# A graph network kernel: the scaling of the turned tiles on ScalarE or on VectorE

**Profile.** How to read it: one execution, slowest core, us unless ns; L and a number is a source line. 1 busy time by engine, 2 the same in 40 slices (tenths; PEclk the granted TensorE clock), 3 DMA queues, 4 the chain that set the end, 5 groups by cost and what they waited for, 6 DMA issues and landing times.

```text
span 6941.9 us, 138589 instructions
## 1 busy us (share of the span) xinstructions
PE 5446.7 (78%) x39109; PEld 4893.5 (70%) x39109; DVE 3251.5 (47%) x8891; ACT 3667.1 (53%) x8878; POOL 2715.0 (39%) x2759
## 2 busy tenths in 40 slices
PE   4555558888888888888978777777768888888887
PEld 2333348777777777777867666666658888888886
DVE  8999974444444344444434333334423433333433
ACT  1111126666565566666646666666754555555553
POOL 0000016555554555555535444444424433333432
PEclk8666679999999899999989898999978777777776
DMA  1111124444443444444443333333332322222221
GB/s 56 40 42 39 40 80 122 127 128 128 124 129 97 133 128 127 129 126 126 127 111 107 95 99 94 95 100 96 96 81 80 83 81 77 79 78 77 82 77 26
DMA packets 697448, 652.94 MB, mean 94 GB/s; under 512 B 114828, under 2 KB 601325, under 8 KB 696589
## 3 DMA queue, kind: packets, MB, share of 16 engines
q1 hardware_dynamic: 552237, 359.05, 17.7%
q0 software_dynamic: 87104, 178.43, 10.5%
q10 hardware_dynamic: 57312, 105.99, 4.8%
HBM read 533.29 MB, written 113.07 MB: 93 GB/s over the span
## 4 chain that ended last, share of the span: by engine, by line
PE 50%; DVE 14%; DVEq 13%; issue 12%; ACT 8%; DMA 1%; SPq 0%; ACTq 0%; POOL 0%; POOLq 0%
PE banks L1457 13%; DVEq L1149 9%; PE banks L1428 7%; PE banks L1467 7%; PE banks L1283 6%; PE banks L1480 5%; PE banks L1438 5%; PE banks L1445 3%; ACT t_sb L787 3%; DVE sums L1154 2%; DVE prod L928 2%; DVE src_hot L1095 1%; ACT L687 1%; DVE spill_is L1120 1%; DVEq L1154 1%
## 5 line engine op out<-in xcount | busy, mean ns | idle before, releaser
L577 POOL DMA_INDIRECT gathered<-table,rows_now x2720 | 2692.7, 990 | 3333.8 <-PE banks L1480 2201.1
L1457 PE MATMUL banks<-code_hot,t_sb 128*128 128x128 f32 x8704 | 1432.5, 315 | 488.9 <-ACT t_sb L787 488.0
L1457 PEld LDWEIGHTS banks<-code_hot,t_sb 128*128 128x128 f32 x8704 | 1234.4, 219 | 555.8 <-ACT t_sb L787 543.7
L797 ACT ACTIVATE g_sb<-banks 128x512 f32<-128x512 f32 x1088 | 1160.9, 1069 | 345.5 <-PE banks L1428 341.8
L1428 PE MATMUL banks<-src_hot,hq 98*128 98x128 f32 x8704 | 1299.1, 298 | 36.1 <-DMA hq<-h 30.6
L1154 DVE TENSOR_TENSOR sums<-sums,banks 128x16 f32 x2176 | 374.4, 172 | 2031.3 <-DVE sums L1154 1098.0
L1428 PEld LDWEIGHTS banks<-src_hot,hq 98*128 98x128 f32 x8704 | 1189.1, 212 | 44.9 <-DMA hq<-h 35.0
L787 ACT ACTIVATE t_sb<-banks,slots 128x128 f32<-128x128 f32 x3264 | 931.6, 369 | 271.6 <-PE banks L1438 98.5
L1480 PE MATMUL banks<-spill_hot,gathered 128*128 128x64 f32 x5440 | 806.9, 283 | 210.0 <-DVE sums L1145 157.6
L1480 PEld LDWEIGHTS banks<-spill_hot,gathered 128*128 128x128 f32 x5440 | 762.6, 208 | 238.5 <-DVE sums L1145 180.1
L806 ACT ACTIVATE acc_sb<-banks 128x256 f32<-128x256 f32 x1088 | 418.4, 385 | 935.7 <-PE banks L1457 935.1
(11 more groups left out here) (160 smaller groups left out, 3980.7 us busy)
## 6 DMA issues: line engine op xcount, KB each, us to landing
hq<-h SPq DMA_DIRECT2D x1088, 196.0 KB
src_line<-cell_src SPq DMA_DIRECT2D x272, 392.0 KB
table<-rows_out ACTq DMA_DIRECT2D x192, 392.0 KB
gathered<-table,rows_now POOLq DMA_INDIRECT x2720, 3.1
table<-rows_out ACTq DMA_DIRECT2D x64, 245.0 KB
h<-hrow ACTq DMA_DIRECT2D x192, 49.0 KB
res<-h SPq DMA_DIRECT2D x128, 49.0 KB
slots<-cell_slots SPq DMA_DIRECT2D x68, 64.0 KB
```

Source lines behind the costliest of these rows:

```text
L577: nc.gpsimd.indirect_dma_start(gathered[:, s, :], None, tables[layer % 2][0:NPAD * R0, :], bass.IndirectOffsetOnAxis(ap=rows_now[par][:, k ...
L797: nc.scalar.activation(to[:, u // 8, 4 * (u % 8):4 * (u % 8) + 4, :, :], g_ps[u % 2].rearrange("p (k g s) -> p k g s", k=4, s=C), ACT.Copy ...
L1457: last = nc.tensor.matmul(acc[:, at:at + CODES], t_sb[u % 2][:, a, :], code_hot[u % 2][:, a, :], start=(a % 2 == 0), stop=(a % 2 == 1))
```

**Timings so far.**

| what | value |
|---|---|
| time, median of 3 runs | 6951.91 us (6946.43 to 6963.11) |
| profiled execution: its time, its span | 6944.82 us, 6941.9 us |
| PE (TensorE matmul) busy | 5446.7 us, 78% |
| PEld (weight load) busy | 4893.5 us, 70% |
| ACT (ScalarE) busy | 3667.1 us, 53% |
| DVE (VectorE) busy | 3251.5 us, 47% |
| POOL (GpSimd) busy | 2715.0 us, 39% |
| 1400 to 2600 us: PE, ACT, DVE busy; granted clock | 1027.79, 725.39, 489.67 us; 0.94 |
| L787 `t_sb`, 3264 operations: busy, mean of one | 931.6 us, 369 ns |

**Reference program.**

```python
def _rgcn_layer(h, W, src, dst, rel, norm, activation):      # three times: relu, relu, none
    t = jnp.einsum('nd,rdo->rno', h, W)
    msg = t[rel, src] * norm
    agg = jax.ops.segment_sum(msg, dst, num_segments=N_NODES)
    ...
x = _layernorm(x + _L0_gnn_ref(x, ...))
h_all = jnp.einsum('ni,rio->rno', x, weight)                 # the gated layer
score = jax.nn.sigmoid(gate_all[src, rel] + gate_bias[rel, 0])
h = relu(segment_sum(score[:, None] * h_all[rel, src], dst) + bias)
x = _layernorm(x + h)
```

**Patch.** In the ungated layers ScalarE no longer scales the turned tiles. VectorE does, with one product of 128x512 per step whose second operand is the slots' weight, repeated along each tile. It stands behind the step's codes, and ahead of the next step's source comparison, the spill matrices and the window additions. The gated layer keeps ScalarE's four operations.

```diff
-            def keep_tiles(layer, i, par, u):
+            def keep_gated_tiles(layer, i, par, u):
                 n = step(layer, i, u)
                 act.wait_ge(t_done, n + 1)
                 wait(act, acc_done, n - 1)
-                if layer == GATED:
-                    act.wait_ge(z_ready, n + (1 - GATED * BATCHES * STEPS))
...
                 for a in range(4):
-                    scale = slot_gate[u % 2][:, a:a + 1] if layer == GATED else slots[par][:, 1, 4 * u + a:4 * u + a + 1]
                     last = nc.scalar.activation(t_sb[u % 2][:, a, :], t_ps[:, a * P:(a + 1) * P], ACT.Copy,
-                                                scale=scale)
+                                                scale=slot_gate[u % 2][:, a:a + 1])
                 last.then_inc(t_kept, 1)
...
             def body(layer, i, half, par, fin, last):        # ScalarE
-                act.wait_ge(slots_loaded[par], aux_uses(layer, i, half, par) * 16 + 16)
                 for u in range(STEPS):
...
-                    keep_tiles(layer, i, par, u)
+                    if layer == GATED:
+                        keep_gated_tiles(layer, i, par, u)
...
+            def keep_tiles(layer, i, par, u):                # VectorE
+
+                n = step(layer, i, u)
+                dve.wait_ge(t_done, n + 1)
+                nc.vector.tensor_tensor(t_sb[u % 2][:, :, :], t_ps.rearrange("p (a d) -> p a d", a=4),
+                                        slots[par][:, 1, 4 * u:4 * u + 4].unsqueeze(2).to_broadcast([P, 4, D]), ALU.mult
+                                        ).then_inc(t_kept, 1)
...
                     find_codes(layer, i, par, u)
+                    if layer < GATED:
+                        keep_tiles(layer, i, par, u)
                     if not last:
                         find_next(layer, i + 1, u, then_last)
```

More of the change, by code:

```diff
@@ L779, in keep_tiles @@
                 wait(act, acc_done, n - 1)
-                if layer == GATED:
-                    act.wait_ge(z_ready, n + (1 - GATED * BATCHES * STEPS))
-                    nc.scalar.activation(slot_gate[u % 2][:, :], z_one[u % 2][:, :], ACT.Sigmoid
-                                         ).then_inc(slot_gates_ready, 1)
-                    act.wait_ge(slot_gates_ready, n + (1 - GATED * BATCHES * STEPS))
+                act.wait_ge(z_ready, n + (1 - GATED * BATCHES * STEPS))
+                nc.scalar.activation(slot_gate[u % 2][:, :], z_one[u % 2][:, :], ACT.Sigmoid
+                                     ).then_inc(slot_gates_ready, 1)
+                act.wait_ge(slot_gates_ready, n + (1 - GATED * BATCHES * STEPS))
                 for a in range(4):
-                    scale = slot_gate[u % 2][:, a:a + 1] if layer == GATED else slots[par][:, 1, 4 * u + a:4 * u + a + 1]
                     last = nc.scalar.activation(t_sb[u % 2][:, a, :], t_ps[:, a * P:(a + 1) * P], ACT.Copy,
-                                                scale=scale)
+                                                scale=slot_gate[u % 2][:, a:a + 1])
                 last.then_inc(t_kept, 1)
```

**Predicted.** The prediction took VectorE's in-order queue to bound most ungated groups: 0.66 x 1.4 + 0.34 x 0.3 = 1.0 us over 204 groups, about +200 us, gated layer unchanged; 7,150 us, range 7,000 to 7,260.

**After the run.** Run time went up by 3.3%.

The kernel became slower: 7179.02 us (median of 4 runs, 7165.63 to 7180.62) against 6949.17 us, 1.0329 times the kernel before, 95% interval 1.0302 to 1.0357, or about +230 us. The forecast was 7,150 us, within 7,000 to 7,260. The profiled execution took 7178.28 us, with a span of 7176.5 us.

What follows compares the result with a forecast made beforehand.

Steps and rivals of the forecast that it cites:

- VectorE, busy only 40%: Ungated layers: VectorE's order already holds TensorE back in about two groups of three (94/143), although VectorE is little busy.
- the second step gets some 0.35 us shorter: Second step of a group: TensorE could go on 0.35 us earlier, the product ending near 3008.8, ScalarE at 3009.16.
- 0.7 us of shift: Second step's product holds back source comparison, spill matrices, additions and so the third step's codes, by 0.7 us.
- 0.7 us for its own product: Third step's matmuls, today right behind the codes, would also wait for that step's own product, another 0.7 us.
- 1.4: Loss in us in a group bound by VectorE's order; the second step's early start doesn't shorten that order.
- a third of the groups has slack: Ungated layers: the other third of groups, weight 0.34, has slack and loses an estimated 0.3 us.
- 1.0 us on average: Mean loss per group in the ungated layers: 0.66 x 1.4 + 0.34 x 0.3 = 1.0 us.
- The share of two thirds: Groups where TensorE waits for VectorE's spill addition: 94 of 143 in 1400:4200, weighted 0.66.
- its strongest rival: Ungated steps: shifts fit into slack, all waits for scaled tiles go (about 197 us), about 6,755 us; chance of faster 0.13.

**Why the prediction was right, and where its sum was not.**

**The main cause** is VectorE's order in the second and third step of a group. There, behind one application of the weights, VectorE has one-hot codes, a source comparison, spill matrices, four window additions and the spill addition to do before TensorE may go on with the third step. A step here is four tiles of 128x128; "first" to "fourth" are the four steps between two applications of the weights, a group. With the product on VectorE in just these two steps, and ScalarE as before in the other two, the kernel took 7313.87 us, 1.0515 times the kernel before (+359 us). With the product on VectorE in the first and fourth step only it took 6785.14 us, 0.9745 times (-170 us). The change does both, and the loss outweighs.

**That VectorE, busy only 40%, is what bounds the third step: right.** Its order is long though it is little busy, because the window additions wait for each other. In the kernel before (page of the profile, then one addition in the second step of a group):

```profile
L1154 DVE TENSOR_TENSOR sums<-sums,banks 128x16 f32 x2176 | 374.4, 172 | 2031.3 <-DVE sums L1154 1098.0
3010.67 0.17 DVE L1154 TENSOR_TENSOR sums<-sums,banks 128x16 f32 x1 [0.75 <-DVE sums L1154]
```

An addition of 0.17 us starts 0.75 us behind the end of the one before it, so four of them take about 3.7 us of the queue. The forecast was that the second step gets some 0.35 us shorter and the third some 1.75 us longer (0.7 us of shift, 0.7 us for its own product, 0.35 us given back). Measured from sum matmuls to sum matmuls, in the means of the three ungated layers, the second got 0.34, 0.29 and 0.28 us shorter and the third 1.46, 1.52 and 1.32 us longer. The product takes 685 ns, but from the codes' start to the product's it is 3016.37 - 3015.77 = 0.60 us: two instructions in a row overlap here, and the product adds 0.6 us to the queue. Two of them make 1.2 us per group, where the forecast took 1.4. The Trainium skill, VectorE: DVE Perf Modes, section on the TRN2 errata, has (N + 151)/0.96 ns for an f32 tensor_tensor addition, 691 ns for 512 elements; the product, a multiplication of the same size, agrees within 1% with its 685 ns.

**That a third of the groups has slack, so 1.0 us on average: the term that was mis-sized.** The order's part (the third step's growth less the second's gain) is 1.12, 1.23 and 1.04 us per group in the three layers, (1.12 + 1.23 + 1.04) x 67 = 227 us instead of 204. There is hardly any slack. The share of two thirds came from counting one kind of wait (94 times in 143 groups, for the spill addition) over a stretch that mixes layers. In the first two layers most groups have it, and in the third the same order of VectorE shows under another name, the normed row. These waits in the first two layers, before (us in total, times, longest):

```profile
PE banks L1480 <- DVE sums L1145: 157.1, 107, 2.3
...
PE banks L1480 <- issue: 38.4, 24, 2.0
```

and after:

```profile
PE banks L1488 <- DVE sums L1151: 279.5, 113, 2.9
...
PE banks L1488 <- issue: 53.8, 26, 2.7
```

The rows are not one wait per group (113 + 26 = 139 is more than the 136 groups). Counted group by group in the traces, TensorE sat idle over 0.3 us ahead of the third step's spill sums in 120 of the 136 groups before, 88% where the forecast took two thirds, and in 134 after. The third layer's wait for the normed row went from 151.8 to 213.1 us.

**TensorE's clock: not foreseen, and a part of the loss.** Behind the longer wait, 2.5 us instead of 1.4 us, the granted clock falls from the 2.4 GHz level to the 1.2 GHz level in most groups of the first two layers, and matmuls between the third and the fourth step run at half speed: that stretch took 5.0 us instead of 3.4 us in 68% of these groups, where it was 24% before. Their granted clock went from 0.94 to 0.90, and the stretch got 0.84 and 0.76 us longer on average, (0.84 + 0.76) x 67 = 107 us. TensorE's idle time in it accounts for only 0.12 and 0.08 us of that. That this is the clock and no other wait was shown by adding work: six matmuls of constants in this wait, in the first two layers, brought the clock back to 0.94 and 0.93 and the time from 7179.02 to 7104.25 us, with the time from second to third step unchanged (6.63 and 6.69 us against 6.66 and 6.71). The 75 us are no more than a part of the clock's price here, as the extra matmuls did not save every group (43% and 37% of them still took over 4.9 us). TensorE: Matmul & The Clock Gate in the Trainium skill, section on what is actually happening, says that "the default state is throttled, and activity releases the throttle"; by that rule filled waits keep the matmuls behind them at the full level, and the traces agree in the first two layers (0.94 and 0.93 where it was 0.90). It did not pay everywhere: with the same matmuls added in the third layer too, that layer took 1655 instead of 1572 us, and the whole kernel 7179.19 us, as if nothing had been added.

**No term for the fourth step: missed, in the third layer.** The prediction's sum had no gain outside the second and third step, and its strongest rival was that all waits for scaled tiles go, down to 6,755 us. A part of that rival came true. In the third layer ScalarE's tiles of the fourth step stand behind a table load of 1.28 us, a sigmoid and two scaled rows. A product on VectorE passes them by. One fourth step of the third layer in the kernel before (start us, length us):

```profile
4419.07 1.28 ACT L687 ACT_TABLE_LOAD   x1 [0.73 <-DVE logits L1087]
...
4420.60 0.62 ACT L690 ACTIVATE rows_out<-banks,gates 98x128 f32<-98x128 f32 x2
...
4421.12 1.14 ACT L787 ACTIVATE t_sb<-banks,slots 128x128 f32<-128x128 f32 x4
...
4422.31 2.08 PE L1457 MATMUL banks<-code_hot,t_sb 128*128 128x128 f32 x8 [1.74 <-ACT t_sb L787]
```

and one in the changed kernel, whose sum matmuls wait for nothing:

```profile
4529.73 1.28 ACT L687 ACT_TABLE_LOAD   x1 [0.73 <-DVE logits L1085]
...
4530.34 0.69 DVE L1113 TENSOR_TENSOR t_sb<-banks,slots 128x512 f32<-128x512 f32 x1
...
4531.26 0.62 ACT L690 ACTIVATE rows_out<-banks,gates 98x128 f32<-98x128 f32 x2
...
4531.47 1.11 PE L1465 MATMUL banks<-code_hot,t_sb 128*128 128x128 f32 x8
```

From the third to the fourth step it took 1.06 us less on average in this layer, 1.06 x 67 = 71 us. With the product in the fourth step alone, in all three layers, the kernel took 6797.88 us, 0.9762 times the kernel before.

**The sum.** 227 us of order, 107 us between third and fourth step in the first two layers and -71 us there in the third make +263 us. The stretch from the fourth step to the end of the weights got 0.14, 0.01 and 0.28 us shorter, -29 us; in the third layer a part of that is that six idle stretches inside the weight matmuls (13.5 us) became two (3.0 us). Why is open. That leaves about +234 us in the whole groups. The spans of the three layers show +240 (4407 against 4167 us), the gated one -11, the stretch ahead of the layers +6, and the time +230. The forecast of +200 us had the mechanism and the direction, a somewhat small first term, and neither of the other two. That these offset each other for the larger part is luck: it kept the total near the forecast.

Left open: how the second and third step share the 359 us is read from the traces alone, as they were not tried one at a time. The two halves add up to 359 - 170 = 189 us where the whole change costs 230. In the ungated layers they do add up (384 - 138 = 246 us against 240); the rest lies in the gated layer and ahead of the layers, whose code is the same and whose spans still moved by up to 23 us. With the product in the first step too, in addition to the fourth, the time was 13 us lower, which the intervals don't tell apart.

**What to carry to other kernels.**

Before work moves to the engine with the lower busy share, look step by step for the place where that engine's in-order queue is the last to end, under every name that its waits have; the same move can win in one step and lose in the next, and can be made for the winning steps alone. When a wait of TensorE gets longer, price the half-clock matmuls behind it too. When a run comes out at no difference, split it by stages before believing it: with matmuls added to a wait in all three layers, 54 and 23 us won and 83 us lost looked like nothing.

**What the runs showed of the hardware.**

More TensorE work made the changed kernel faster: 816 added f32 matmuls in waits, 204 us of TensorE time by the trace, 75 us less. The clock fell behind one wait of 2.53 us and a second one of 0.32 us that had short work between them, with the engine otherwise busy; behind the wait of 1.45 us at the same place in the kernel before it mostly stayed at full level (granted 1.00 through that group). VectorE additions of 0.17 us that wait for each other started 0.92 us apart. A VectorE product of 128x512 that reads PSUM and a broadcast operand took 685 ns, about as long as the comparison of the same size that reads SBUF (683 ns), where ScalarE's four operations took 1.14 us.
